# Casts of two FFN streams spread over a loop body, and a product over four PSUM banks

**Profile.** One profiled execution on the slowest core, in us unless ns is written; L12 is line 12 of the kernel. 1 busy time (PEld: TensorE's weight loads), 2 busy tenths in 40 slices (PEclk: granted clock), 3 DMA queues, 4 the chain that ended last, 5 costly groups with the idle time before them and its releaser, 6 DMA issues.

```text
span 4918.0 us, 145877 instructions
## 1 busy us (share of the span) xinstructions
PE 4347.8 (88%) x51000; PEld 2698.7 (55%) x51000; DVE 3640.5 (74%) x6691; ACT 3218.8 (65%) x5966; POOL 803.0 (16%) x1024
## 2 busy tenths in 40 slices
PE   3836899988998999978999889998899898998996
PEld 2715745565555755567455665556555575555554
DVE  4877866786777967778777877778777797775556
ACT  3635667666775767756776667766677576775675
POOL 4101100220002200031101210022100220001014
PEclk9957999988998989989999889998899899999996
DMA  2000000000000000000000000010000000000000
GB/s 55 1 0 1 1 0 0 20 1 2 7 7 25 1 5 7 7 23 0 6 7 7 22 1 7 7 26 2 2 7 7 25 1 4 7 7 5 7 8 23
DMA packets 29172, 43.54 MB, mean 9 GB/s; under 512 B 10632, under 2 KB 24776, under 8 KB 28936
## 3 DMA queue, kind: packets, MB, share of 16 engines
q1 hardware_dynamic: 24624, 40.32, 3.1%
q10 hardware_dynamic: 2744, 0.01, 0.0%
q0 software_dynamic: 1568, 0.03, 0.0%
HBM read 21.05 MB, written 19.27 MB: 8 GB/s over the span
## 4 chain that ended last, share of the span: by engine, by line
PE 59%; DVE 23%; issue 9%; ACT 5%; DVEq 1%; POOL 1%; ACTq 1%; DMA 1%; POOLq 0%; SPq 0%
PE ps L1593 9%; PE ps L1595 9%; PE ps L1584 7%; PE ps L1604 7%; PE ps L1607 6%; PE ps L1623 4%; PE ps L1616 3%; DVE scratch L853 3%; DVE mx L851 3%; DVE ls L857 3%; DVE scratch L844 3%; ACT pr L1226 3%; PE ps L664 2%; PE ps L678 2%; PE ps L682 2%
## 5 line engine op out<-in xcount | busy, mean ns | idle before, releaser
L941 DVE COPY us<-ps 128x448 f32<-128x448 f32 x448 | 279.7, 624 | 472.8 <-PE ps L1584 460.8
L1189 ACT ACTIVATE gs<-ps 128x448 f32<-128x448 f32 x448 | 243.8, 544 | 583.4 <-PE ps L1607 576.3
L1189 ACT ACTIVATE scratch<-ps 128x512 f32<-128x512 f32 (+3 forms) x512 | 398.3, 805 | 205.8 <-PE ps L1513 197.3
L751 POOL COPY ysl<-arena 112x192 f32 (+1 forms) x448 | 164.2, 366 | 2186.2 <-PE ps L1584 2165.8
L1281 ACT ACTIVATE hs<-ps 128x448 f32<-128x448 f32 x896 | 439.6, 547 | 84.2 <-PE ps L1593 79.3
L1593 PE MATMUL ps<-us,c_w 49*128 49x448 f32 x1792 | 470.0, 602 | 9.6 <-DVE us L941 9.4
L1584 PE MATMUL ps<-upT_s,ysl 112*128 112x224 f32 x1792 | 443.3, 371 | 30.9 <-POOL ysl L751 28.5
L1595 PE MATMUL ps<-us,c_w 128*128 128x448 f32 x896 | 469.1, 606 | 0.0
L1604 PE MATMUL ps<-hs,c_w2q 128*64 128x448 f32 x1792 | 440.4, 570 | 0.0
L1607 PE MATMUL ps<-he,c_w2q 128*64 128x448 f32 x1792 | 416.8, 544 | 0.0
L1584 PEld LDWEIGHTS ps<-upT_s,ysl 112*128 112x128 f32 x1792 | 334.1, 196 | 114.5 <-issue 82.7
(11 more groups left out here) (177 smaller groups left out, 9429.2 us busy)
## 6 DMA issues: line engine op xcount, KB each, us to landing
out<-ostage SPq DMA_DIRECT2D x91, 144.0 KB
xi<-in_x SPq DMA_DIRECT2D x24, 504.0 KB
xi<-in_x SPq DMA_DIRECT2D x8, 450.0 KB
out<-ostage SPq DMA_DIRECT2D x91, 19.5 KB
xi<-in_x SPq DMA_DIRECT2D x24, 68.2 KB
out<-xb SPq DMA_DIRECT2D x3, 504.0 KB
out<-ostage SPq DMA_DIRECT2D x91, 4.5 KB
arena<-in_pos ACTq DMA_DIRECT2D x49, 0.2 KB
```

Source lines behind the costliest of these rows:

```text
L941: nc.vector.tensor_copy(us[:, :], ps[:, 0, 0:PW]).then_inc(ma["us"], 1)
L1189: return nc.scalar.activation(dst, src, ACT.Copy)
```

**Timings so far.**

| quantity | value |
|---|---|
| time, median of 3 (lowest to highest) | 4921.36 us (4921.25 to 4922.85) |
| the profiled execution: its own time / its span | 4919.85 us / 4918.0 us |
| TensorE matmul (PE) busy | 4347.8 us, 88% |
| VectorE (DVE) busy | 3640.5 us, 74% |
| ScalarE (ACT) busy | 3218.8 us, 65% |
| GpSimd (POOL) busy | 803.0 us, 16% |
| chain that ended last | PE 59%, DVE 23%, issue 9%, ACT 5% |
| mean granted TensorE clock | 0.925 of full speed |

**Task.**

```python
x = x + _L0_conv_ref(_ln_c(x), ...)          # shifted-window attention and a channel gate
t = t + _L0_ffn_ref(_ln_t(t), W1, b1, W2, b2)  # stream A in the kernel
x = x + _L1_conv_ref(_ln_c(x), ...)          # upsample, pointwise layers with a square, lowpass, downsample
t = t + _L1_ffn_ref(_ln_t(t), W1, b1, W2, b2)  # stream B in the kernel

def _qlinear(x, W, b):                       # both FFNs: 48 -> 192 -> 48
    y = q_acc(jnp.einsum('bsk,nk->bsn', q_mul(x), q_mul(W)))   # q_mul: 5e2m, q_acc: 5e10m
    return q_acc(y + q_mul(b))
h = jax.nn.relu(_qlinear(x, W1, b1)); y = _qlinear(h, W2, b2)

# _L1_conv_ref, its end
h = h @ W2.T + b2
hl = _lpf_rfft(hc, cutoff=0.5)
out = hl[:, :, ::2, ::2]
```

**Change tried.**

`job_hq` gets an argument that says which of its two casts it issues. Stream A's first cast goes to step 2, its second stays in step 3. Stream B's first cast goes ahead of the copy of `us` in step 3, its second follows the second relu, and stream A's bias add moves behind it. In `down` the filtered products use banks 4 to 7 in place of 4 and 5, and the pieces of the normalisation move to earlier groups on VectorE and ScalarE.

```diff
-        def job_hq(v, S, n):
+        def job_hq(v, S, n, parts=(0, 1)):
             L = S["L"]
-            for hh in range(2):
+            for hh in parts:
...
-                    if s == 2 and ks:
-                        job_var(v, rn, ks)
+                    if s == 2:
+                        if ks:
+                            job_var(v, rn, ks)
+                        if j is not None:
+                            job_hq(v, SA, na, (0,))
                     if s == 3:
                         if j is not None:
-                            job_hq(v, SA, na)
+                            job_hq(v, SA, na, (1,))
                         if ks:
                             job_rstd(v, rn, ks)
                         if nxt:
                             job_q(v, rn, ks[0], min(ks[1], 2), na + 1 if j is not None else None,
                                   nb + 1 if b is not None else None)
+                    if s == 3 and b is not None:
+                        job_hq(v, SB, nb, (0,))
                     if i is not None:
                         if nxt or s == 0:
                             step_u(n0 + u + 2)
...
                     if s == 3:
+                        if b is not None:
+                            job_relu(v, SB, nb, 1)
+                            job_hq(v, SB, nb, (1,))
                         if j is not None:
                             job_y(v, SA, na)
-                        if b is not None:
-                            job_relu(v, SB, nb, 1)
-                            job_hq(v, SB, nb)
...
-                                            ps[0:H, 4 + k % 2, 0:CG * W].rearrange("p (b a) -> p b a", b=CG), ALU.add)\
+                                            ps[0:H, 4 + k % 4, 0:CG * W].rearrange("p (b a) -> p b a", b=CG), ALU.add)\
                         .then_inc(ta["x"], 1)
-                    if k == 3:
+                    if k == 1:
                         tail_2(j)
-                    if k == 6:
+                    if k == 4:
                         tail_3(j)
...
-                    if j is not None and k == 1:
+                    if j is not None and k == 0:
                         job_square(a, j * ROUNDS + FT + 1, (2, 3))
-                    if j is not None and k == 5:
+                    if j is not None and k == 3:
                         job_std(a, j * ROUNDS + FT + 1, (2, 3))
...
             def down_f(i, k):
                 p.wait_ge(ta["zt"], i * NG + k + 2)
-                if k > 1:
-                    p.wait_ge(ta["x"], i * NG + k)
-                mm(ps[0:H, 4 + k % 2, 0:CG * W], dnT[:, :], zT[:, k % 2, :], start=True, stop=True).then_inc(ta["f"], 1)
+                if k > 3:
+                    p.wait_ge(ta["x"], i * NG + k - 2)
+                mm(ps[0:H, 4 + k % 4, 0:CG * W], dnT[:, :], zT[:, k % 2, :], start=True, stop=True).then_inc(ta["f"], 1)
```

**Outcome.** Faster: a run takes 1.5% less time than it did.

The changed kernel takes 4846.43 us, the median of five runs (4842.61 to 4847.80), against 4921.36 us: 0.9845 of the time before, 95% interval 0.9834 to 0.9856, or 75 us less. The profiled execution took 4846.35 us for a span of 4844.5 us.

What follows compares the result with a forecast made beforehand. TensorE was taken to set the pace where the change acts, with VectorE's own work ending the changed downsampling stage. Bodies 25 us plus downsampling 35 us made 60 us less: 4861 us, range 4842 to 4895 us.

Steps and rivals of the forecast that it cites:

- the wait of 0.29 us ahead of stream B's second product is won in each of 98 bodies, 25 us: Bodies with stream B: the gap the casts cause ahead of its second product goes, 98 x 0.29 = 28 us, 25 taken.
- B's values come 0.8 us earlier, so the gap closes: Third step of a body: one 0.46 us cast and A's 0.35 us bias add leave B's path, more than the gap.
- The copy of `us` isn't pushed: Third step of a body: B's first cast takes the place of A's ahead of this copy, which has 0.50 us slack.
- the rival by which 98 bodies would lose 45 us: B's first cast pushes the us copy by 0.46 us; downsampling gives back 35, so 4931 us; slower by over 0.2%: 0.03.
- nothing is won in the 14 bodies without convolution: There the moved cast still runs ahead of the same last cast on VectorE; about 60 us of waits probably stay.
- 5 us in each of seven downsampling stages, 35 us: Downsampling stages with stream A: TensorE runs on, and VectorE's work ends near 2127.4 instead of 2132.4.
- the earlier place of the normalisation: Downsampling: four banks and the normalisation chain two groups earlier together let TensorE run on; no separate size given.
- VectorE's seven adds behind the normalisation were to end the stage: Downsampling: adds of groups 5 to 11 after the chain, 7 x 0.97 us, end near 2127.4, before 2132.4.
- the lower pace after the stop goes too: Downsampling: after the 3.71 us wait two passes take 1.81 us instead of 0.92; lower pace costs about 3 us more.

**Why the prediction was right, and which terms were off.**

4861 us was forecast, 4842 to 4895 us, and 4846.43 us measured. The main cause is as forecast and has two parts. Streams A and B are the two feed-forward layers whose chunks run in the loop bodies beside the convolution. TensorE sets the pace in these bodies, and it no longer waits there for VectorE's last cast: the body with both streams went from 24.74 to 24.26 us, and with the moved casts and bias add alone the kernel took 4875.8 us, 45.6 us less. In the downsampling stage TensorE no longer stops while VectorE finishes the normalisation: with that part alone (four banks and the earlier groups) the kernel took 4888.9 us, 32.5 us less. The forecast gain of 60 us was 15 us short, and its two terms were not equally well founded.

**Forecast: the wait of 0.29 us ahead of stream B's second product is won in each of 98 bodies, 25 us.** The place was right and the size wrong: the gain was 0.48 us in the 70 bodies of five fine stages with both streams and 0.40 us in the 14 of the sixth, 39 us together, and 0.12 us in the 14 bodies of the last fine stage, which has no stream A. The 0.29 us is the idle time that the trace prints between the end of one matmul and the start of the next. But a matmul that waits for nothing starts before the printed end of the one ahead: the one after the 0.58 us matmul now starts 0.42 us after its start, and before the change it started 0.87 us after it (2030.66 to 2031.53). The difference, 0.45 us, is nearly the whole 0.48 us that the body won. The Trainium skill, page "Perfetto Trace Analysis", section "Tensor Engine Instruction (MATMUL, LD_WEIGHTS)", says that the end of a matmul in a profile is a model, not a measurement. The trace agrees, with 0.58 us printed against 0.42 us to the next start.

**Forecast: B's values come 0.8 us earlier, so the gap closes.** It closed, but B's values came only 0.54 us earlier: from VectorE's copy of `gT` ahead of them to the end of the last cast it was 1.90 us before (2029.48 to 2031.38) and is 1.36 after (2012.72 to 2014.08). The bias add of 0.35 us held up what followed by only 0.26 us, from start to start: with the bias add moved and the casts left together the body took 24.48 us, and the gap was only half closed. The split of the casts on top of that closed the rest, 0.22 us.

**Forecast: the copy of `us` isn't pushed.** It held: that copy's slack was 0.50 us before and is 0.51 us after, so the rival by which 98 bodies would lose 45 us didn't happen.

**Forecast: nothing is won in the 14 bodies without convolution.** Something was lost: 0.41 us each, 5.7 us. With stream A's casts put back together in that stage alone, its body went from 11.12 to 10.71 us. The step that failed is that an independent instruction moved ahead of the same last cast changes nothing. The two casts and the relu between them began 0.27 us later behind the variance sum; what causes that isn't known. Another 0.12 us is the wait between a relu and the cast that reads it, which the other cast used to fill. Where TensorE sets the pace the step held: the 14 bodies with convolution and stream A alone take 22.68 us before and after.

**Forecast: 5 us in each of seven downsampling stages, 35 us.** The seven stages went from 208.9 to 175.5 us: 33.3 us, or 4.8 each. That this term came out so close is in part luck, as three points of its account differ. First, some of it is the casts' doing: with the downsampling part alone the stages lost 30.0 us, so the casts added 3.4, nearly all of it between the convolution's last product and the first transpose (19.9 us in sum without the moved casts, 16.6 with them); with the casts alone the stages lost 7.1. Second, the forecast gave the earlier place of the normalisation a share. With four banks and the old place the stages took 174.6 us, so inside them it earned nothing; with two banks and the early place they took 212.1 us, more than before, with a stop of 3.61 us as of old. It is the banks that let TensorE run on. Third, VectorE's seven adds behind the normalisation were to end the stage, 5 us earlier than before. They do run in one piece of 6.29 us, and they hold TensorE up once, for 0.87 us, but they end only 4.1 us earlier a stage. TensorE doesn't wait for the last of them: in each of the seven stages it starts the upsampling 2.0 us before they end, where it started 1.2 to 1.8 us before their end in the kernel before.

**Forecast: the lower pace after the stop goes too.** It did: the pair of passes behind the stop takes 0.98 us where it took 1.81. Three rows show the granted clock: from and to, us, then the busy time (and instructions) of TensorE, its weight load, VectorE, ScalarE and GpSimd, the granted clock as a share of full speed, and transfers. The first two are of the kernel before, the whole stretch of one stage and the 3 us behind the stop; the third is the same stage in the changed kernel.

```profile
2104.00:2131.00 27.00, 23.10 (x120) 16.81 (x121) 19.70 (x24) 12.54 (x26) 16.41 (x12) 0.82 0.03 7
2125.00:2128.00 3.00, 2.76 (x9) 1.82 (x10) 1.79 (x3) 0.17 (x1) 0.00 (x0) 0.50 0.00 0
2084.00:2108.00 24.00, 21.54 (x123) 16.05 (x124) 18.89 (x24) 12.90 (x27) 16.06 (x12) 0.90 0.03 8
```

Behind the stop of 3.71 us the clock stood at 0.50, the lower of its two levels. In the changed kernel it stands at 1.00 from 2089 to 2108, and the 0.90 comes from the first 5 us of the stage. With two banks put back the stop and the slower passes (1.81 us) came back together.

Together, 39 + 2 + 33 us less, 6 us more, and 2 us less in the last downsampling stage make 70 of the 75 us. The rest lies within what the stretches around attention vary by from run to run. That last stage takes 20.2 or about 22 us, and not in step with either part of the change, so its 2 us are not put down to one.

**What to carry to other kernels.**

Read what a wait costs from start to start, against the same pair of instructions where nothing waits; the printed idle time gave 0.29 us for a gap of 0.45. When one engine's burst of small work stops another through a pair of buffers, try more buffers before moving the burst: here four banks brought the gain, and the burst moved without them only moved the stop. When an instruction that stood behind a pair, one of which reads what the other writes, is moved ahead of both, look at the stages where nothing else fills the gap: here it cost 0.41 us a body.

**What the runs showed of the hardware.**

VectorE's short instructions of the normalisation are far longer in the downsampling stage than elsewhere. VectorE's rows of the changed kernel, timeline: the same chain on as many elements, first at the end of the first fine stage, where GpSimd runs nothing, then in a downsampling stage, with GpSimd's row ahead of it:

```profile
410.12 0.20 DVE L559 RECIPROCAL st<-st 112x8 f32<-112x8 f32 x1 [0.28 <-ACT st L554]
410.36 0.17 DVE L561 SCALAR_TENSOR_TENSOR st<-st 112x8 f32<-112x8 f32 x1
410.56 0.17 DVE L563 TENSOR_TENSOR st<-st 112x8 f32<-112x8 f32 x1
410.76 0.17 DVE L565 SCALAR_TENSOR_TENSOR st<-st 112x8 f32<-112x8 f32 x1
410.96 0.56 DVE L579 TENSOR_TENSOR xb<-scratch,st 112x384 f32<-112x384 f32 x1
...
2096.28 9.78 POOL L784 TENSOR_TENSOR xr<-xi,hs 112x448 f32<-112x448 f32 x7 [1.43 <-ACT hs L1423]
...
2098.56 0.20 DVE L559 RECIPROCAL st<-st 112x8 f32<-112x8 f32 x1
2098.80 0.21 DVE L561 SCALAR_TENSOR_TENSOR st<-st 112x8 f32<-112x8 f32 x1
2099.04 1.29 DVE L563 TENSOR_TENSOR st<-st 112x8 f32<-112x8 f32 x1
2100.37 1.29 DVE L565 SCALAR_TENSOR_TENSOR st<-st 112x8 f32<-112x8 f32 x1
2101.70 1.69 DVE L579 TENSOR_TENSOR xb<-scratch,st 112x384 f32<-112x384 f32 x1
```

While GpSimd adds, at 9.78 / 7 = 1.40 us an add, lines 563 and 565 take 1.29 us for 0.17 and line 579 takes 1.69 us for 0.56; the reciprocal, with one operand, stays at 0.20 us, and so does line 561, which has two, at 0.21 us. The chain is 4.8 to 4.9 us long in each of the seven stages, and 1.4 us without GpSimd beside it; with two banks TensorE stopped behind it for 3.71 us. Line 563 takes 1.29 to 1.30 us in all seven stages and 0.17 to 0.19 us in the 135 other places of the trace. The Trainium skill, page "SBUF — State Buffer", section "SBUF: two separate sides", has VectorE and GpSimd share a pair of ports under an exclusive lock, which a VectorE instruction with two SBUF inputs needs against a GpSimd one that reads there. The trace agrees for these three, each 1.1 us longer, which is less than one GpSimd add. Line 561 doesn't fit so easily: it has two inputs and took 0.20 to 0.24 us in all seven stages. It may have fallen between two adds each time, but that isn't shown. No run here took the GpSimd adds out of the downsampling stage, so that they are the cause is argued from the rows and not shown.
